# Node and gate stages fused into one program, expert pairs written out (graph attention and expert FFN, one core)

## The diff under test

- Node and gate are one program. It goes block by block and treats the blocks in nine groups of 3, 4, 7, 7, 7, 7, 7, 4 and 3. Once a group's rows are routed, VectorE numbers them (`gate(t)`) and GpSimd scatters that group's records, while later blocks are still being projected.
- Each expert gets a fixed region of 50 columns of places, so that a place is known before all rows are counted; at the end, the used columns are picked out by one indirect gather (`map_places`, `fill_places`). The records carry the difference of the two logits, and the softmax over the top two is computed after that gather.
- The second layernorm pass is dropped: the double normalization is one scale (`sqrt` of variance times 1+eps plus eps squared), which ScalarE applies. gamma is folded into the router's weights, beta into its bias. b_ff enters as one more matmul of one row.
- GpSimd no longer divides the attention outputs or adds b_ff; VectorE does the division. b2 is added by VectorE in the expert stage, by the pair's expert number (`expert_of`).
- Small weights are loaded in `phase_prepare`, W_ff stays in SBUF, and W1 and W2 come expert by expert in the node stage.
- In `phase_experts`, GpSimd and VectorE have their 56 pairs written out; the place numbers are read where they lie, with no copies.

```diff
+SIZES = (3, 4, 7, 7, 7, 7, 7, 4, 3)
+REGION = 2 * -(-ROWS // PAIR)
+COLUMNS = (EXPERTS - 1) * REGION + 2 * (PAIRS - EXPERTS + 1)
...
 def phase_node(nc, core, d):
...
+                for n in range(XSLOTS):
+                    load_x(n)
+                for n in range(END):
+                    if n < BLOCKS:
+                        write_out(n)
+                    if n + XSLOTS < BLOCKS:
+                        load_x(n + XSLOTS)
+                    for q in pairs_at(n, 2):
+                        for m in ROW_PAIRS[q][2]:
+                            write_z(m)
+                    if n == 24:
+                        sp.dma_start(core.b2[:, :, :], d["b2"].partition_broadcast(P)).then_inc(core.b2_in, 16)
+                    if n >= 14 and n % 4 == 2 and (n - 14) // 4 < EXPERTS:
+                        load_expert(sp, core, d, (n - 14) // 4)
...
             @block.gpsimd
...
+                for t in range(GROUPS_OF):
+                    pool.wait_ge(placed, t + 1)
+                    for n in range(FIRST_OF[t], LAST_OF[t] + 1):
+                        for r in range(TOP):
+                            pool.indirect_dma_start(d["place_table"],
+                                                    bass.IndirectOffsetOnAxis(ap=place_i[:, n, r:r + 1], axis=0),
+                                                    record[:, n, r, :], None).then_inc(scattered, 16)
+                pool.wait_ge(source_done, 1)
+                pool.wait_ge(scattered, 16 * TOP * BLOCKS)
+                pool.indirect_dma_start(taken[:, :, :].rearrange("j p k -> j (p k)"), None,
+                                        d["place_table"].rearrange("(j p) k -> j (p k)", p=P),
+                                        bass.IndirectOffsetOnAxis(ap=source_i[0:PLACES, 0:1], axis=0)
+                                        ).then_inc(taken_in, 16)
...
             @block.vector
...
+                def normalized(n):
+                    if n >= 3:
+                        dve.wait_ge(s["o_tp"], n - 2)
+                    dve.tensor_tensor(o[:, n % 3, :].rearrange("p (h k) -> p h k", k=DH),
+                                      y_at(n).rearrange("p (h k) -> p h k", k=DH),
+                                      inv_l[:, n, :].unsqueeze(2).to_broadcast([P, HEADS, DH]), ALU.mult
+                                      ).then_inc(s["o"], 1)
...
+                def gate(t):
...
+                    dve.wait_ge(s["lg"], hi)
...
+                    dve.wait_ge(pos_done, t + 1)
+                    then(dve.tensor_tensor(pos[:, 0:g, :],
+                                           lp[t % 2][:, POS:POS + EXPERTS * g].rearrange("p (e b) -> p b e", e=EXPERTS),
+                                           over_blocks(base[:, :]), ALU.add))
+                    for r in range(TOP):
+                        then(dve.tensor_tensor(key[:, 0:g, :], mask[:, r, 0:g, :], pos[:, 0:g, :], ALU.mult))
+                        then(dve.tensor_reduce(place[:, r, 0:g], key[:, 0:g, :], X, ALU.add))
+                    dve.tensor_copy(place_i[:, lo:hi, :], place[:, :, 0:g].rearrange("p r b -> p b r")).then_inc(placed, 1)
...
+                for n in range(END):
+                    if n < BLOCKS:
+                        node_rows(n)
+                    if n + 2 < BLOCKS:
+                        normalized(n + 2)
+                    if n < BLOCKS:
+                        moments(n)
+                        aggregate(n)
...
+                    if n - 1 in LAST_OF:
+                        scales(LAST_OF.index(n - 1))
+                    for t in groups_at(n, 3):
+                        gate(t)
+                map_places()
+                fill_places()
...
             @block.tensor
...
+                def project(n):
+                    pe.wait_ge(s["oT"], n + 1)
+                    if n >= 2:
+                        pe.wait_ge(s["y1"], n - 1)
+                    for k in range(KC):
+                        pe.matmul(yp[n % 2][:, 0:D], oT[:, n % 3, k, :], core.wffT[:, k, :], start=(k == 0), stop=False)
+                    pe.matmul(yp[n % 2][:, 0:D], core.ones[0:1, :], core.b_ff[:, :], start=False, stop=True
+                              ).then_inc(s["yp"], 1)
...
 def phase_experts(nc, core, d):
...
-                    pool.tensor_copy(node_in[:, 0, :], places[:, bass.ds(first, 2), 0]).then_inc(staged_in, 1)
...
+                def gather(T):
+
+                    if T >= 1:
+                        pool.wait_ge(rows_in, 32 * T)
+                        pool.wait_ge(tp_done, T)
+                    at = 2 * T if T < PAIRS else 0
                     for half in range(2):
                         pool.indirect_dma_start(rows[:, half, :], None, d["z_table"],
...
+                                                bass.IndirectOffsetOnAxis(ap=places[:, at + half, 0:1], axis=0),
                                                 bounds_check=last_node, oob_is_err=False).then_inc(rows_in, 16)
...
+                def add(T):
+
+                    if T >= 1:
+                        pool.wait_ge(added, 32 * T)
                     for half in range(2):
+                        pool.wait_ge(y_done, 2 * T + half + 1)
                         pool.indirect_dma_start(d["out"],
...
+                for T in range(PAIRS + 3):
+                    if T <= PAIRS:
+                        gather(T)
+                    if T >= 3:
+                        add(T - 3)
...
+                    e = dve.value_load(core.expert_of[0:1, T:T + 1], min_val=0, max_val=EXPERTS - 1)
...
+                        dve.tensor_tensor(row.unsqueeze(1), yp[half][:, 0:D].unsqueeze(1),
+                                          core.b2[:, bass.ds(e, 1), :], ALU.add).then_inc(yp_used, 1)
+                        dve.wait_ge(yp_used, 2 * T + half + 3)
+                        dve.tensor_scalar(row, row, places[:, 2 * T + half, 1:2].bitcast(F32), None, ALU.mult
                                           ).then_inc(y_done, 1)
...
+                    pe.wait_ge(core.w_in, 32 * (e + 1))
                     with pe.Fori(lo, hi) as T:
```

More of the change, by code:

```diff
@@ L72 @@
 assert ST * SB == BLOCKS and VISITS % (2 * BATCH) == 0 and D == HEADS * DH
+SIZES = (3, 4, 7, 7, 7, 7, 7, 4, 3)
+FIRST_OF = [sum(SIZES[:t]) for t in range(len(SIZES))]
+LAST_OF = [sum(SIZES[:t + 1]) - 1 for t in range(len(SIZES))]
+ROW_PAIRS = [(t, i, tuple(range(FIRST_OF[t] + 2 * i, min(FIRST_OF[t] + 2 * i + 2, LAST_OF[t] + 1))))
+             for t in range(len(SIZES)) for i in range(-(-SIZES[t] // 2))]
+REGION = 2 * -(-ROWS // PAIR)
+COLUMNS = (EXPERTS - 1) * REGION + 2 * (PAIRS - EXPERTS + 1)
+XSLOTS = 8
+ZSLOTS = 8
+assert sum(SIZES) == BLOCKS
 class Core:
@@ L95, in need @@
         eng.wait_ge(sem, count)
[L98 to L106, removed]
 def tensors(nc, stack):
@@ new lines, in phase_node @@
+        sums = sb("n_sums", [P, BLOCKS, HEADS], F32)
+        o = sb("n_o", [P, 3, D], F32)
+        oT = sb("n_oT", [P, 3, KC, P], F32)
+        stats = sb("n_stats", [P, BLOCKS, 6], F32)
+        mv = sb("n_mv", [P, BLOCKS, 2], F32)
+        std = sb("n_std", [P, BLOCKS], F32)
+        rstd = sb("n_rstd", [P, BLOCKS], F32)
+        shift = sb("n_shift", [P, BLOCKS], F32)
+        z = sb("n_z", [P, ZSLOTS, D], F32)
+        zT = sb("n_zT", [P, 2, 2 * KC, P], F32)
+        eps2 = sb("n_eps2", [P, 1], F32)
@@ L1042, in phase_node @@
[L1042 to L1057, removed]
@@ new lines, in phase_node @@
+        own_pair = sb("g_own_pair", [1, PAIRS], F32)
+        before = sb("g_before", [P, P], BF16)
+        ones = sb("g_ones", [P, P], BF16)
+        keep = sb("g_keep", [P, EXPERTS, MOST + 1], F32)
+        logits = sb("g_logits", [P, MOST, EXPERTS], F32)
+        left = sb("g_left", [P, MOST, EXPERTS], F32)
+        key = sb("g_key", [P, MOST, EXPERTS], F32)
+        mask = sb("g_mask", [P, 2, MOST, EXPERTS], F32)
+        top = sb("g_top", [P, 2, MOST], F32)
+        best = sb("g_best", [P, MOST], F32)
@@ new lines, in phase_node @@
+        chosen = sb("g_chosen", [P, EXPERTS, MOST + 1], BF16)
+        upto = sb("g_upto", [P, EXPERTS, MOST + 1], BF16)
+        carry = sb("g_carry", [P, EXPERTS], BF16)
+        pos = sb("g_pos", [P, MOST, EXPERTS], F32)
+        place = sb("g_place", [P, TOP, MOST], F32)
+        place_i = sb("g_place_i", [P, BLOCKS, TOP], I32)
+        record = sb("g_record", [P, BLOCKS, TOP, 2], I32)
+        count_i = sb("g_count_i", [P, 2, EXPERTS], I32)
+        pairs = sb("g_pairs", [P, 2, EXPERTS], F32)
@@ new lines, in phase_node @@
+        jump = sb("g_jump", [P, 3, EXPERTS], F32)
+        source = sb("g_source", [P, 1], F32)
+        source_i = sb("g_source_i", [P, 1], I32)
+        later = sb("g_later", [1, PAIRS, EXPERTS], F32)
+        expert = sb("g_expert", [1, PAIRS], F32)
+        taken = sb("g_taken", [PLACES, P, 2], I32)
+        ids = sb("g_ids", [PLACES, P], F32)
+        gaps = sb("g_gaps", [PLACES, P], F32)
+        lead = sb("g_lead", [P, 5, PLACES], F32)
+        inv_bank = ps("n_inv_l", [P, 512], F32)
```

(244 more changed lines are left out.)

599 lines of the change are left out of this document (178 added, 421 removed).

## The program it belongs to

```python
x = x + gnn(layernorm(x), edges)       # x: 6250 x 256 f32, 200000 edges, sorted by receiver
#   q, k, v = x @ W_qkv.T + b;  att = softmax over each receiver's edges;  out @ W_ff.T + b_ff
x = x + ffn(layernorm(x))              # 8 experts, the best 2 for each row
#   xn = layernorm(x) * gamma + beta;  logits = xn @ Wr + br;  w = softmax(top 2)
#   y  = sum over e of w[e] * (gelu(xn @ W1[e] + b1[e]) @ W2[e] + b2[e])
```

## Baseline

| | |
|---|---|
| median of three runs | 3211.4 us |
| the profiled execution's own time, its span | 3207.23 us, 3205.4 us |
| mean granted TensorE clock | 0.929 of full speed |
| busy share PE / PEld / DVE / ACT / POOL | 85% / 65% / 72% / 61% / 65% |
| granted clock in 200 to 2200 us, 2300 to 2700 us, 2900 to 3206 us | 0.99, 0.50 to 0.74, 0.99 |
| HBM traffic over the span | 165 GB/s |

### One profiled run, no edit

The page is one execution under the profiler, slowest core; times in us unless marked ns, Lnnn a source line. Parts: engine busy times, 40 slices in busy tenths (PEclk is TensorE's granted clock), DMA queues, the critical chain, the costliest instruction groups (busy, mean ns, idle before and its releaser), DMA issues. The chain is left out here.

```text
span 3205.4 us, 55687 instructions
## 1 busy us (share of the span) xinstructions
PE 2726.8 (85%) x12452; PEld 2071.5 (65%) x12452; DVE 2301.4 (72%) x5106; ACT 1966.1 (61%) x6060; POOL 2083.8 (65%) x2242
## 2 busy tenths in 40 slices
PE   8979999989999999989899999988757670799998
PEld 5557667667766776667677776766435530677776
DVE  7769999999999999999999999998535530222222
ACT  1168888888888888888888888887322210222222
POOL 1067777777777777777777777777123156576776
PEclk9989999999999999999999999999666655899999
DMA  5667777777777777777777777777342120233332
GB/s 174 143 199 214 213 214 214 212 213 214 214 214 214 214 214 215 213 214 214 213 213 215 214 214 214 214 213 197 65 153 69 52 70 12 53 60 60 59 60 35
DMA packets 239726, 528.37 MB, mean 165 GB/s; under 512 B 61994, under 2 KB 120484, under 8 KB 239333
## 3 DMA queue, kind: packets, MB, share of 16 engines
q0 software_dynamic: 158528, 464.24, 52.4%
q1 hardware_dynamic: 74261, 54.14, 5.9%
q10 hardware_dynamic: 6672, 6.95, 0.7%
HBM read 485.01 MB, written 43.82 MB: 165 GB/s over the span
## 5 line engine op out<-in xcount | busy, mean ns | idle before, releaser
L731 POOL DMA_INDIRECT a_kv_ring<-kv_table,a_meta x1664 | 1585.9, 953 | 616.1 <-issue 450.7
L879 PE MATMUL a_total<-a_kv_ring,a_onehot 128*128 128x264 f32 x3328 | 945.1, 408 | 153.0 <-DVE a_total L826 138.6
L863 PE MATMUL a_q_edge<-acc,a_onehotT 128*128 x3328 | 893.4, 391 | 35.5 <-DVE a_prod L747 20.2
L879 PEld LDWEIGHTS a_total<-a_kv_ring,a_onehot 128*128 128x128 f32 x3328 | 576.8, 193 | 278.1 <-DVE a_kv_ring L814 160.4
L863 PEld LDWEIGHTS a_q_edge<-acc,a_onehotT 128*128 128x128 f32 x3328 | 586.8, 191 | 235.2 <-issue 172.0
L747 DVE TENSOR_TENSOR a_prod<-a_q_edge,a_kv_ring 128x512 f32<-128x512 f32 x832 | 567.9, 683 | 171.7 <-DVE a_att L756 90.5
L950 ACT ACTIVATE a_onehot<-iota_bf,a_meta 128x128 f32<-128x128 bf16 x1664 | 576.0, 402 | 9.9 <-DMA a_meta<-meta_table 9.9
L814 DVE TENSOR_TENSOR a_kv_ring<-a_p,a_kv_ring 128x512 f32<-128x512 f32 x832 | 563.3, 678 | 18.0 <-ACT a_p L991 17.4
L756 DVE TENSOR_REDUCE a_att<-a_prod 128x16 f32<-128x512 f32 x832 | 558.1, 671 | 0.4
L969 ACT COPY acc<-a_total 128x264 f32 x832 | 314.7, 378 | 384.2 <-PE a_total L879 345.7
L960 ACT ACTIVATE a_onehot<-a_onehot,ones 128x256 f32<-128x256 f32 x832 | 434.0, 522 | 0.1
(11 more groups left out here) (245 smaller groups left out, 2393.7 us busy)
## 6 DMA issues: line engine op xcount, KB each, us to landing
a_kv_ring<-kv_table,a_meta POOLq DMA_INDIRECT x1664, 3.7
kv_table<-p_kv SPq DMA_DIRECT2D x49, 256.0 KB, 2.3
w<-in_W SPq DMA_DIRECT2D x2, 4096.0 KB
a_begins<-begins_table SPq DMA_DIRECT2D x104, 64.5 KB, 3.8
n_x<-in_x SPq DMA_DIRECT2D x7, 896.0 KB, 5.1
z_table<-n_ln SPq DMA_DIRECT2D x49, 128.0 KB, 1.7
out<-acc SPq DMA_DIRECT2D x7, 896.0 KB, 4.1
p_x_t<-in_x ACTq DMA_DIRECT2D x6, 896.0 KB, 5.7
```

What stands on the lines that cost most here:

```text
L731: pool.indirect_dma_start(kv_ring[:, 2 * slot + u, :], None, d["kv_table"], bass.IndirectOffsetOnAxis(ap=meta[:, c, 2 * n + u:2 * n + u + ...
L863: mm = pe.matmul(q_edge[(c * STEPS + s) % 3][:, u * D:(u + 1) * D], onehotT[:, s % 2, u, :], core.acc[:, bass.ds(blk * W + (W + HEADS), D) ...
L879: mm = pe.matmul(total[:, 0:W], onehot[:, slot, u, :], kv_ring[:, 2 * slot + u, D - HEADS:2 * D], start=False, stop=True, skip_group_check ...
```

## A guess before measuring

Behind attention the longer of GpSimd's scatters and the node loop bounds: 5 + 152 + 40, about 200 us, 200 saved; experts, bound by TensorE, save about 40. 3211 less 240 gives about 2970 us, between 2930 and 3030.

## Timing with the edit

Run time went down by 4.5%.

The kernel after takes 3066.2 us (median of four, 3064.7 to 3071.1), the kernel before, with a fourth run, 3210.6 us: ratio 0.9551, 95% interval 0.9535 to 0.9568. It is faster by 144 us where 240 were forecast, and lies above the stated range of 2930 to 3030 us. The profiled execution of the kernel after has a span of 3064.8 us.

| stretch | before, us | after, us | difference |
|---|---|---|---|
| start to the last attention copy | 2333.6 | 2349.3 | +15.7 |
| last attention copy to first turned expert rows | 401.1 | 288.3 | -112.8 |
| first turned expert rows to the end | 470.7 | 427.2 | -43.5 |

A forecast was written before the change was run, and what follows sets the result against it.

The forecast's parts named there:

- the main source of the gain: Behind attention: 98 scatters, 1.4 us apart, about 138 us, run under the node work instead of after all blocks are routed.
- the node loop: Behind attention: 49 blocks at an estimated 2.5 to 3.9 us each; at 3.1 us a block, 152 us.
- the tail behind it: Behind the last block: its gate, six scatters, the gather of used places, late softmax and first rows, about 40 us.
- the reason for the expert stage's gain: Expert stage: without its copies GpSimd drops under TensorE's roughly 7.4 us a pair; 56 pairs save about 40 us.
- Attention is left alone: Attention stage: the change does not touch it and acts only behind it.
- The stated way to lose: Half-clocked TensorE waits for VectorE's gate chains, over 8 us a block; b2 slows pairs to 8.2; near 3225 us; slower 0.03.

## Looking back

### Why the prediction was wrong in size

It forecast 2970 us, between 2930 and 3030; measured were 3066. The direction held and the main source of the gain was named; the node loop, the tail behind it and the reason for the expert stage's gain were not right. Against its terms the loop took 70 us more (222 for 152), the tail 20 more (59.7 for 40), and attention ended 16 us later.

- **The main cause of what was gained.** The 98 scatters of place records moved under the node loop, in which the 49 blocks of rows are projected, normalized and routed one by one. With all scatters held back until the last group was placed, the kernel took 3165 us, 99 us more than the 3066 of the kernel after. The prediction named this gain rightly. The expert stage, with its 56 pairs written out, gave another 43.5 us (470.7 to 427.2 us from the first turned expert rows to the end). A third gain was eaten up: with the scatters held back, the stretch from the last row sum (VectorE adding x to the last block's projection) to the first turned expert rows took 160.4 us (2571.5 to 2731.9), against 208.6 before (the first scatter came 19 us behind the last row sum, against 53 before); the node loop's growth from 177.5 to 222.4 us cost about as much.
- **The step that failed: the node loop's cost.** The prediction took 3.1 us a block, 152 us. It measured 4.63 us a block, 222 us from the first row sum to the last. Its estimate counted VectorE's operations and a low TensorE clock, but gave no price to the one-row matmul by which the change adds b_ff. TensorE was the limit: busy for 203 of 223 us. Without that matmul the loop took 159 us and the kernel 2999.7 us; with a one-row matmul back, in a place where no row sum waits for it directly, 225 us and 3062 us. So TensorE's time decided, not the hand-offs.
- **Why so dear.** Its own busy time was 52 us, but the kernel lost 66 us to it. The granted clock of the loop was 0.59 with the one-row matmul, 0.76 without it, and 0.91 when the same two passes of 256 columns were made with 128 rows (b_ff on all partitions times the identity). That last form computes the same result and takes 2999.1 us: adding b_ff then costs nothing that shows. The clock is what costs the time: within the one run of the kernel after, with the same one-row matmul in each block, row sums stood 2.6 to 3.8 us apart from 2531 to 2541 us, and 5.5 to 6.3 us apart from 2560 to 2578. Two windows of these stretches (window, length, busy us and instructions of PE, PEld, DVE, ACT, POOL, granted clock, DMA share, GB/s):

```profile
2530.00:2540.00 10.00, 9.38 (x52) 6.74 (x51) 3.81 (x12) 3.56 (x8) 4.36 (x5) 0.97 0.93 74
...
2560.00:2570.00 10.00, 9.81 (x36) 7.57 (x35) 2.77 (x10) 3.48 (x8) 3.88 (x5) 0.50 0.24 67
```

- **How near the forecast of the loop was.** The prediction's likeliest case, 3.1 us a block, is close to what the form with 128 rows measured, 3.37 us (161.9 / 48). Part of that is luck: the case was made up from VectorE's operations, and in that run, too, VectorE waited 61 us for the projection.
- **The tail was mis-sized.** From the last row sum to the first turned expert rows the prediction had about 40 us, with six scatters in it; it took 59.7 us. A group of seven blocks is routed seven steps behind its last block, so the seventh of the nine groups was placed only at 2584 us, 6 us after the last row sum at 2578, and 28 scatters of 1.27 us each, about 36 us, stood behind the loop. The timeline of the kernel after shows the first two and the last of them, with only GpSimd's own issue gaps of 0.3 us between:

```profile
2584.72 0.97 POOL L1161 DMA_INDIRECT place_table<-g_record,g_place_i  x1 [19.61 <-DVE g_place_i L1283]
2585.99 0.97 POOL L1161 DMA_INDIRECT place_table<-g_record,g_place_i  x1 [0.30 <-issue]
...
2619.03 0.97 POOL L1161 DMA_INDIRECT place_table<-g_record,g_place_i  x1 [0.30 <-issue]
```

- **The expert stage: right in size, its cause not shown.** Forecast were 40 us, measured 43.5, and the pair came down to TensorE's pace, 7.35 us. The forecast's 7.4 us for that pace isn't in the pair that it read: there TensorE's work takes 7.57 us (2837.69 to 2845.26), which would save 28 us over 56 pairs, so the size was partly luck. The prediction credited the gain to dropping GpSimd's copies. With the copies put back in the written-out form the stage took 429.3 us, against 427.2: copies from constant places and their waits cost 1.18 us a pair, those of the loop before, with places and waits from registers, 2.76 us. So writing the pairs out was enough without dropping the copies; whether dropping them alone would have been enough in the loop was not tried, nor how the 1.6 us divide among register addresses, waits on registers and the loop itself.
- **"Attention is left alone" was not quite so.** Its last copy came 15.7 us later. 4.0 us of that stood before its first gather (167.3 to 171.3 us). From the first gather to the last it took 2100.9 us instead of 2091.8, 9.1 us more, and the gather instruction itself 953 ns median instead of 946. The cause of the 7 ns stays open. GpSimd's attention program is the same in both kernels; the new one merges two semaphores of VectorE's there, but with that and GpSimd's expert copies put back the gather had 946 again.
- **The stated way to lose came half true.** TensorE did run at half clock for most of the loop, but not because it waited for VectorE's gate chains: those waits were 10.4 us. The time given for that case, 3225 us, doesn't follow from its own terms either: 8 us a block adds 36 us behind attention and 8.2 us a pair adds 7 us, which makes about 3254 us.

The Trainium skill, page "TensorE: Matmul & The Clock Gate", Part 1, says that the clock gate follows how busy the engine has been. The expert stage agrees: TensorE was busy for 407 of 412 us there, at 0.99. By busy time the two forms of the b_ff matmul do not: the trace has TensorE busy for 203 of 223 us at 0.59 with one row, and for 128 of 162 us at 0.91 with 128 rows, so here the measurement decides, and the form of the matmul has to be read beside the busy time. The two stretches hold as many matmuls (660 and 659), and at half clock the same matmuls take longer, so the busy share itself grows as the clock falls and can't settle the cause alone.

### What to carry to other kernels

Price every instruction that a change adds to the engine that its new schedule makes the limit, and look at that engine's granted clock, not only at its busy time. A bias by a one-row matmul looks free in columns; compare it with the same columns over all rows before settling on it. When work is moved under a loop, count what is still queued when the loop ends: groups that are handed over late leave their work behind it.

### What the runs showed of the hardware that was not expected

- A one-row fp32 matmul of 256 columns in each block went with a granted clock of 0.59 over a stretch in which TensorE was nearly always busy; the same columns with 128 rows went with 0.91, and a block took 3.37 us instead of 4.63. What of the form does it (rows, weights or data) was not separated. The weight load of the one-row matmul also started late: the load unit was idle for 28.4 us before the 98 loads, against 3.6 us with 128 rows.
- One-row matmuls don't always go with a low clock. Attention has some as well (198 of eight columns at 252 ns and 198 of one column at 207 ns between 200 and 2200 us of the kernel after), and the granted clock there is 0.99.
- The same GpSimd gather took 946 ns median in two of seven kernels and 953 to 957 ns in the others, and attention's gathers, first to last, took 2091 to 2092 us in those two and 2101 to 2106 in the others.
